# Graph attention kernel: destination terms of seven tiles gathered ahead of the barrier, first softmax batch of four tiles, buffers cleared by DVE

### What does this kernel compute?

```python
h = (x @ W).reshape(N, HEADS, HID)
a_src = jnp.sum(h * att_src, axis=-1)
a_dst = jnp.sum(h * att_dst, axis=-1)
e = jax.nn.leaky_relu(a_src[src] + a_dst[dst], NEG_SLOPE)
m = jax.ops.segment_max(e, dst, num_segments=N)
e = jnp.exp(e - m[dst])
s = jax.ops.segment_sum(e, dst, num_segments=N)
alpha = e / (s[dst] + 1e-16)
msg = alpha[:, :, None] * h[src]
out = jax.ops.segment_sum(msg, dst, num_segments=N)
...
h = gat_conv(x, src, dst, W1, att_src1, att_dst1, b1)
h = jax.nn.relu(h)
h = gat_conv(h, src, dst, W2, att_src2, att_dst2, b2)
h = jax.nn.relu(h)
return h @ fcW + fcb
```

### What was edited?

The destination gathers of tiles 0 to 6 leave the loop: they read a small copy of the first seven tiles (`att_start`), stored by SP with the first part of the table, and run at the end of the stage before, ahead of the barrier, for both layers. The first two batches of two tiles become one of four, the extra schedule of the first three batches is dropped, and the clearing of `near_h`, `near_q`, `x_plus`, `same`, `m_att` and the wide iota moves from GpSimd to DVE. ACT loads its table right behind the first barrier. Some buffers share memory for that.

```diff
-BATCHES = [(0, 2), (2, 2), (4, 3), (7, 3), ...
+BATCHES = [(0, 4), (4, 3), (7, 3), ...
+EARLY_BATCHES = 2
+EARLY_TILES = BATCHES[EARLY_BATCHES][0]
...
         def stage_of(b, stage):
-            if b < 3:
-                return ((-6, -5, -4, -3), (-4, -3, -2, -1), (-1, 0, 1, 1))[b][stage]
             return BATCHES[b][0] - 6 + stage
...
             def att_store(n, part):
...
+                if part == 0:
+                    sp.dma_start(att_start[n].rearrange("(t p) a -> p t a", p=P), att[n][:, 0:EARLY_TILES, :]).then_inc(att_first, 16)
...
+            def early_dst(n):
+                pool.wait_ge(att_first, 16 * (n + 1))
+                for t in range(EARLY_TILES):
+                    att_of(n, t, dst_ok, dst_att, att_start[n], start_end)
+
+            pool.wait_ge(hot_used, COUNT_STEPS)
+            pool.memset(src_att, 0.0)
+            pool.memset(dst_att, 0.0)
+            pool.drain()
+            early_dst(0)
             pool.drain().then_inc(phase, 1)
             pool.wait_ge(phase, 5)
-            pool.memset(src_att[:], 0.0)
-            pool.memset(dst_att[:], 0.0)
-            pool.memset(same[:], 0.0)
-            pool.memset(m_att[:], 0.0)
-            pool.memset(half_neg[:], -0.5)
-            pool.iota(iota_wide[:], ...)
-            pool.drain().then_inc(consts, 1)
...
                 for t in range(4):
-                    att_of(t, src_ok, src_att)
-                    att_of(t, dst_ok, dst_att)
+                    att_of(n, t, src_ok, src_att, att_rows[n], nodes_end)
                 if n == 0:
-                    pool.memset(near_h[:], 0.0)
-                    pool.memset(near_q[:], 0.0)
-                    pool.memset(x_plus[:], 0.0)
-                    pool.drain()
+                    pool.wait_ge(buffers_cleared, 1)
                 rows_of(0)
                 rows_of(1)
                 done = 4
...
                     for t in range(done, upto):
-                        att_of(t, src_ok, src_att)
+                        att_of(n, t, src_ok, src_att, att_rows[n], nodes_end)
                         if upto - done == 1:
                             power(i - 1)
-                        att_of(t, dst_ok, dst_att)
+                        if t >= EARLY_TILES:
+                            att_of(n, t, dst_ok, dst_att, att_rows[n], nodes_end)
                     done = max(done, upto)
                     rows_of(i + 4)
+                if n == 0:
+                    early_dst(1)
...
             act.wait_ge(phase, 5)
+            act.preload_act_table_set("natural_log_exp_and_others")
...
             dve.wait_ge(phase, 5)
+            dve.memset(near_h[:], 0.0)
+            dve.memset(near_q[:], 0.0)
+            dve.drain().then_inc(buffers_cleared, 1)
+            dve.memset(same[:], 0.0)
...
             dve.drain().then_inc(rows_made, 1)
+            dve.memset(x_plus[:], 0.0)
```

More of the change, by code:

```diff
@@ L45 @@
 SLOTS = 4
-BATCHES = [(0, 2), (2, 2), (4, 3), (7, 3), (10, 4), (14, 5), (19, 7)] + [(t, min(8, NT - t)) for t in range(26, NT, 8)]
+BATCHES = [(0, 4), (4, 3), (7, 3), (10, 4), (14, 5), (19, 7)] + [(t, min(8, NT - t)) for t in range(26, NT, 8)]
 LISTS = [(t, min(8, NT - t)) for t in range(0, NT, 8)]
@@ L122, in gnn_ffn_kernel @@
         att_rows = [dram(f"att_rows{n}", (NPAD, ATT)) for n in (1, 2)]
+        att_start = [dram(f"att_start{n}", (EARLY_TILES * P, ATT)) for n in (1, 2)]
         ps = [ctx.enter_context(nc.psum_tensor(f"ps{n}", [P, 1024], F32)) for n in range(4)]
@@ L170, in gnn_ffn_kernel @@
         half_step = sbw("half_step", [P, 1])
+        att_pair = sbw("att_pair", [P, 2 * 2 * 2 * BATCH_MOST * ATT])
+        src_att, dst_att = (att_pair[:, a:a + 4 * BATCH_MOST * ATT].rearrange("p (s c t a) -> p s c t a", s=2, c=2, a=ATT)
+                            for a in (0, 4 * BATCH_MOST * ATT))
+        hot_lo = att_pair[:, 0:PER_STEP * P].bitcast(BF16).rearrange("p (u n) -> p u n", n=P)
         ix_got = [sem("ix_got0"), sem("ix_got1")]
@@ L192, in gnn_ffn_kernel @@
         fcb_wide = stage[:, 2, 0:D]
-        att_rows_in = sbe("att_rows_in", [2 * KH + KD, P])
         prod = sbe("prod", [P, H])
+        att_rows_in = prod[0:2 * KH + KD, 0:P]
         wa_f = sbe("wa_f", [P, KH, 2 * HEADS])
@@ L202, in gnn_ffn_kernel @@
         before_me = sbe("before_me", [P, 1])
-        hot_lo = sbe("hot_lo", [P, 2 * PER_STEP, P], BF16)
         hot_hi = sbe("hot_hi", [P, 2 * PER_STEP, 2 * TT], BF16)
@@ L269, in gnn_ffn_kernel @@
         att_stored = sem("att_stored")
+        att_first = sem("att_first")
         early.close()
@@ L279, in gnn_ffn_kernel @@
         half_mask = sbg("half_mask", [P, HEADS])
-        src_att = sbg("src_att", [P, 2, 2, BATCH_MOST, ATT])
-        dst_att = sbg("dst_att", [P, 2, 2, BATCH_MOST, ATT])
         edge_terms = sbg("edge_terms", [P, 4, 2, CHAINS])
@@ L347, in gnn_ffn_kernel @@
         small_in = sem("small_in")
+        buffers_cleared = sem("buffers_cleared")
         rows_made = sem("rows_made")
@@ L829, in _, with fetch @@
                 pool.tensor_tensor(to_lo, staged(n, w), to_hi.bitcast(F32), ALU.subtract)
+            nodes_end = pool.to_reg(NPAD - 1)
+            halves_end = pool.to_reg(2 * NPAD - 1)
+            start_end = pool.to_reg(EARLY_TILES * P - 1)
+            def fetch(to, rows_of, index, end, got):
+                pool.indirect_dma_start(out=to, out_offset=None, in_=rows_of,
+                                        in_offset=bass.IndirectOffsetOnAxis(ap=index, axis=0),
+                                        bounds_check=end, oob_is_err=False).then_inc(got, 16)
@@ new lines, in att_of @@
+            def att_of(n, t, index, to, rows_of, end):
+                if not 0 <= t < NT:
+                    return
+                b = batch_of(t)
+                g, j = nth_batch(n, b), t - BATCHES[b][0]
+                if j == 0:
+                    if n == 0:
+                        pool.wait_ge(index_ready, (t + BATCHES[b][1] - 1) // 8 + 1)
+                    if g >= 2:
+                        pool.wait_ge(terms_packed, g - 1)
+                fetch(to[:, g % 2, 0, j, :], rows_of, index[:, 0, t, :], end, att_got[g % 2])
+                fetch(to[0:C1, g % 2, 1, j, :], rows_of, index[0:C1, 1, t, :], end, att_got[g % 2])
@@ L833, in _ @@
-            pool.memset(dst_att[:], 0.0)
-            pool.memset(same[:], 0.0)
-            pool.memset(m_att[:], 0.0)
-            pool.memset(half_neg[:], -0.5)
-            pool.iota(iota_wide[:], pattern=[[1, 2 * P]], base=0, channel_multiplier=0, allow_small_or_imprecise_dtypes=True)
-            pool.drain().then_inc(consts, 1)
-            nodes_end = pool.to_reg(NPAD - 1)
-            halves_end = pool.to_reg(2 * NPAD - 1)
-            def gat_layer(n):
[L843 to L860, removed]
@@ L912, in gat_layer @@
                     for t in range(done, upto):
-                        att_of(t, src_ok, src_att)
+                        att_of(n, t, src_ok, src_att, att_rows[n], nodes_end)
                         if upto - done == 1:
                             power(i - 1)
-                        att_of(t, dst_ok, dst_att)
+                        if t >= EARLY_TILES:
+                            att_of(n, t, dst_ok, dst_att, att_rows[n], nodes_end)
                     done = max(done, upto)
                     rows_of(i + 4)
+                if n == 0:
+                    early_dst(1)
+                    for b in range(EARLY_BATCHES):
+                        pool.wait_ge(att_got[nth_batch(1, b) % 2], 64 * tiles_in_slot(1, b) - 32 * BATCHES[b][1])
                 overfull(pool, n, overfull_tile)
@@ L1107, in _ @@
             gat_layer(1)
-            act.wait_ge(consts, 3)
-            act.preload_act_table_set("natural_log_exp_and_others")
+            act.wait_ge(consts, 2)
             act.wait_ge(to_log, 1)
@@ L1255, in _ @@
             pe.wait_ge(phase, 5)
-            pe.wait_ge(consts, 2)
             pe.wait_ge(rows_made, 1)
@@ L1720, in _ @@
             dve.wait_ge(phase, 5)
+            dve.memset(near_h[:], 0.0)
+            dve.memset(near_q[:], 0.0)
+            dve.drain().then_inc(buffers_cleared, 1)
+            dve.memset(same[:], 0.0)
+            dve.memset(m_att[:], 0.0)
+            dve.memset(half_neg[:], -0.5)
+            dve.tensor_copy(iota_wide[:, 0:P], iota[:])
+            dve.tensor_scalar(iota_wide[:, P:2 * P], iota[:], float(P), None, ALU.add)
             dve.wait_ge(small_in, 16)
@@ L1727, in _ @@
                 dve.tensor_tensor(fc_lo[:, k, D:D + EXPERTS], folded(k), fc_hi[:, k, D:D + EXPERTS].bitcast(F32), ALU.subtract)
-            dve.wait_ge(consts, 2)
             dve.tensor_scalar(row_int[:], part_no[:], C1 - 1, None, ALU.bitwise_and)
@@ L2071, in _ @@
             gat_layer(1)
-            dve.wait_ge(consts, 3)
+            dve.wait_ge(consts, 2)
             dve.tensor_scalar(work[:], gates[:], GATE_MIN, None, ALU.max)
```

### What does the profiler show before the change?

How to read it: one execution, slowest core, us unless ns; L and a number is a source line. 1 busy time by engine, 2 the same in 40 slices (tenths; PEclk the granted TensorE clock), 3 DMA queues, 4 the chain that set the end, 5 groups by cost and what they waited for, 6 DMA issues and landing times.

```text
span 3151.5 us, 52415 instructions
## 1 busy us (share of the span) xinstructions
PE 2741.9 (87%) x18191; PEld 2595.5 (82%) x18193; DVE 2241.9 (71%) x5798; ACT 1119.6 (36%) x2044; POOL 1478.6 (47%) x1473
## 2 busy tenths in 40 slices
PE   8999999489999999999999458998999995118998
PEld 8999999389999999999999457888888885117776
DVE  6887785567766666666665458888888885886662
ACT  2222222233333333333332134555555553102332
POOL 6760122674343444444210565666766621006776
PEclk9999999699999999999999678999999997559999
DMA  3343453234344343434442235566655655006887
GB/s 112 122 136 130 136 155 121 79 110 110 106 125 117 111 121 105 121 105 118 115 116 81 70 107 156 177 187 190 189 182 185 187 184 178 0 0 126 140 140 130
DMA packets 219825, 400.30 MB, mean 127 GB/s; under 512 B 95782, under 2 KB 96054, under 8 KB 219552
## 3 DMA queue, kind: packets, MB, share of 16 engines
q1 hardware_dynamic: 139152, 261.57, 26.1%
q0 software_dynamic: 80400, 135.28, 19.6%
HBM read 290.33 MB, written 145.82 MB: 138 GB/s over the span
## 4 chain that ended last, share of the span: by engine, by line
PE 55%; DVE 19%; issue 7%; POOL 7%; DVEq 6%; DMA 3%; ACT 2%; POOLq 1%; ACTq 0%; SPq 0%
PE ps L1275 10%; PE ps L1277 9%; PE ps L1276 9%; PE ps L1238 3%; PE ps L1240 3%; PE ps L1239 3%; PE ps L1302 3%; DVE act_lo L1896 2%; DVE gathered L1884 2%; POOL src_att L844 2%; POOL dst_att L844 2%; POOL out_dram L966 2%; DVE msg_lo L1861 1%; DVEq L1865 1%; PE ps L1316 1%
## 5 line engine op out<-in xcount | busy, mean ns | idle before, releaser
L1275 PE MATMUL ps<-w_hi,act_hi 128*128 128x344 f32 x1896 | 620.3, 327 | 0.0
L1277 PE MATMUL ps<-w_hi,act_lo 128*128 128x344 f32 x1896 | 606.0, 320 | 0.0
L1276 PE MATMUL ps<-w_lo,act_hi 128*128 128x344 f32 x1896 | 605.5, 319 | 0.0
L844 POOL DMA_INDIRECT near_h<-h_rows,src_ok x158 | 162.8, 1030 | 564.9 <-DVEq L1865 525.5
L844 POOL DMA_INDIRECT src_att<-att_rows,src_ok x316 | 308.2, 975 | 166.7 <-issue 95.6
L844 POOL DMA_INDIRECT dst_att<-att_rows,dst_ok x316 | 344.4, 1090 | 88.5 <-issue 88.5
L1289 PE MATMUL ps<-fc_hi,act_hi 128*128 128x256 f32 (+1 forms) x1264 | 368.7, 292 | 0.0
L1290 PE MATMUL ps<-fc_lo,act_hi 128*128 128x256 f32 (+1 forms) x1264 | 368.0, 291 | 0.0
L1291 PE MATMUL ps<-fc_hi,act_lo 128*128 128x256 f32 (+1 forms) x1264 | 366.4, 290 | 0.0
L1055 ACT ACTIVATE act_hi<-ps 128x1024 fp32r<-128x1024 f32 x158 | 161.2, 1021 | 576.6 <-PE ps L1302 569.9
L1275 PEld LDWEIGHTS ps<-w_hi,act_hi 128*128 128x128 f32 x1896 | 357.8, 189 | 1.5
(11 more groups left out here) (392 smaller groups left out, 6201.0 us busy)
## 6 DMA issues: line engine op xcount, KB each, us to landing
own<-h_rows SPq DMA_DIRECT2D x158, 512.0 KB
h_rows<-h_out SPq DMA_DIRECT2D x79, 512.0 KB, 3.0
h_rows<-result SPq DMA_DIRECT2D x79, 512.0 KB
x_in<-in_x_dram SPq DMA_DIRECT2D x78, 256.0 KB
x_plus<-in_x_dram SPq DMA_DIRECT2D x78, 256.0 KB
out_dram<-result SPq DMA_DIRECT2D x40, 256.0 KB, 2.7
xn_rows<-result SPq DMA_DIRECT2D x40, 256.0 KB, 4.1
out_dram<-bias_row SPq DMA_DIRECT2D x38, 256.0 KB, 3.9
```

The lines of the kernel that those rows point to most:

```text
L844: pool.indirect_dma_start(out=to, out_offset=None, in_=rows_of, in_offset=bass.IndirectOffsetOnAxis(ap=index, axis=0), bounds_check=end, o ...
L1275: pe.matmul(cols, act_hi[:, g % 2, a], w2_hi[:, k, w], start=(k == 0), stop=False)
L1276: pe.matmul(cols, act_hi[:, g % 2, a], w2_lo[:, k, w], start=False, stop=False)
L1277: mm = pe.matmul(cols, act_lo[:, g % 2, a], w2_hi[:, k, w], start=False, stop=(k == KH - 1))
```

### What were the times without the change?

| what | value |
|---|---|
| time, median of 3 (lowest to highest) | 3148.76 us (3148.06 to 3152.65) |
| profiled execution, its time and its span | 3153.27 us, 3151.5 us |
| busy over the span: PE, DVE, POOL, ACT | 87%, 71%, 47%, 36% |
| share of the last chain: PE, DVE, issue, POOL | 55%, 19%, 7%, 7% |
| first gather of layer 1, of layer 2 (start) | 565.67 us, 1753.99 us |
| first rows of neighbours of layer 1, of layer 2 (start of the gather) | 591.79 us, 1774.51 us |
| terms of the first batch added up on DVE, layer 1 and layer 2 (start) | 576.81 us, 1764.96 us |
| end of the first batch's shares on DVE (last row starts), layer 1 and 2 | 592.11 us, 1778.05 us |
| low part of the first message on DVE, layer 1 and layer 2 (start) | 601.22 us, 1787.15 us |
| table load of ACT ahead of the first exponential | 583.03 us, 1.28 us long |

### Faster or slower?

New time over old: 0.9895, so faster.

The changed kernel took 3115.85 us (median of 4, 3114.72 to 3119.68) against 3148.49 us (3148.06 to 3152.65): ratio 0.9895, 95% interval 0.9883 to 0.9907, 32.6 us less. Its profiled execution took 3116.64 us and spans 3114.5 us, 37.0 us less than the span before; the profiled execution of before was 4.8 us above its own median.

The account below looks back on a forecast made before the run. GpSimd's gather queue was taken to bound each layer's start, then PE in layer 1 and mostly DVE in layer 2. Gains of 17 + 14 = 31 us from 3148.8 gave 3118 us, range 3107 to 3130 in 8 of 10.

Parts of the forecast that it names:

- The bound: Start of each layer: GpSimd's queue of gathers; later PE in layer 1, mostly DVE in layer 2, so gains stay.
- Layer 2, 14 us predicted: Start of layer 2: rows of tile 3 at about 1802 instead of 1815.55 us, 14 us gained, not 18.
- Layer 1, 17 us predicted: Start of layer 1: PE's closed wait of 10.17 us and a first product about 7 us sooner, together 17 us.
- about 7 us sooner: Layer 1's first product, at 615.90 us: gains from no late rows, no second batch in between, no 1.28 us table load.
- The wait of 10.17 us: PE in layer 1: closes because the rows of tile 3 leave some 18 us earlier.
- about 613: Layer 1: start of the rows of tile 3 in us, some 18 us earlier than 631.43.
- the clearing cost nothing: DVE behind the barrier: the clearing falls into its wait for a load and costs nothing.
- the sum: Whole kernel: 17 us from layer 1 and 14 us from layer 2 make 31 us, giving 3118 us.
- The other side: Both layers: batch of four delays first shares, later gathers slip about 6 us, 3160 us; slower overall had chance 0.02.

### Why was the prediction right, and where it was not?

**The main cause.** The kernel is 32.6 us faster (3148.49 to 3115.85 us) mainly because fourteen destination gathers a layer moved from behind the barrier, where GpSimd's queue set the pace, to idle time ahead of it. With these gathers alone put back behind the barrier, and the batch of four, its steps and the clearing kept, the start of layer 1 was 13.8 us longer and that of layer 2 11.0 us: 24.8 of the 37.3 us by which the two starts became shorter between the two traces. That kernel took 3142.70 us, ratio 0.9991 (0.9982 to 1.0001), where the whole change has 0.9895 (0.9883 to 0.9907): by the times, too, the gathers make most of the gain. The clearing on DVE and the early table load alone are worth 7.5 us of the starts (3141.55 us, ratio 0.9981). The batch of four added to them, without early gathers, shortens the starts by another 5.0 us, but its median, 3142.70 us, shows no gain; some 3 us are given back from the 51st to the 71st tile of layer 2, which take 199.2 to 199.3 us in the four traces with the batch of four and 195.7 to 196.8 in the four without it.

**The bound was read rightly.** The prediction said that GpSimd's queue bounds the start of each layer, that layer 1 is bound by PE later, and that a gain at the starts stays. From the 21st tile of layer 1 to the first gather of layer 2 the kernels take 841.6 and 841.7 us: what layer 1 gained stays. From the 21st tile of layer 2 to the end they take 1101.5 and 1100.2 us.

**Layer 2, 14 us predicted, 14.8 measured.** The prediction said that GpSimd would have to wait at the rows of tile 2 until the first messages free their buffer, some 30 us behind the layer's first gather, and that the rows of tile 3 would then come 14 us earlier, not 18. The wait is there, 6.30 us, it ends 29.2 us behind the first gather, and the rows of tile 3 start 48.5 us after the first gather instead of 61.6, 13.1 us earlier. With early gathers for four tiles instead of seven, layer 2's start lost 2.2 us of 14.8: the last three tiles' gathers mostly fill that wait.

**Layer 1, 17 us predicted, 22.5 measured: one step was wrong in its reason, and the sizes were low.** The first product was to start about 7 us sooner; counted from the barrier it was 52.3 - 43.3 = 9.0 us. The wait of 10.17 us that PE has behind its first products was to close because the rows of tile 3 leave 18 us earlier. It closed, but early rows alone would have left most of it. With early gathers for tiles 0 to 3 and the old batches the rows of tile 3 started 52.8 us after the barrier, against 67.9 before and 48.1 in the changed kernel, and PE still waited 6.91 us, with no gather in the chain of that wait. With the whole change and only the batch of tiles 4 to 6 put back to its old steps, PE waited 6.53 us, layer 1 was 7.3 us longer and the kernel took 3125.43 us. With four tiles early, the old batches and the batch of tiles 4 to 6 alone at earlier steps, the wait was gone. The old steps had the shares of that batch found by DVE and turned by PE in one step, ahead of the last third of a product in PE's order. So some 3 us of the 10.17 were late rows (10.17 - 6.91), and the rest was the two stages in one step. The change dropped those steps along with the batches of two. The prediction read the diff's new schedule as a matter of when the first shares come, and gave its worth to the gathers.

That the rows of tile 3 in layer 1 came out as forecast, 613.19 us against about 613, was in part luck. The prediction left out that GpSimd runs earlier once it no longer clears buffers (with the clearing and the table load moved alone, these rows started 6.1 us earlier), and that it waits at the rows of tile 2 in layer 1 too (6.59 us); the two nearly cancel. On DVE the clearing cost nothing, as forecast: behind it DVE still waited 0.36 us for the load.

**What the sum left out.** 9.0 and 10.17 us make 19.2 of the 22.5 us. Most of the other 3.3 is PE's clock behind the wait. PE's windows (length, busy time and instructions, granted clock, DMA share, GB/s) of before, then of after:
```profile
645.00:655.00 10.00, 5.08 (x20) 0.50 0.19 53
655.00:665.00 10.00, 10.00 (x62) 0.96 0.24 44
```
```profile
645.00:655.00 10.00, 10.00 (x65) 1.00 0.25 58
655.00:665.00 10.00, 10.00 (x68) 1.00 0.65 182
```
Behind the 10.17 us of idle time PE came back at 0.50 of full speed, the level of 1.2 GHz, and its first matmuls took 0.49 us where they take 0.32 at 1.00. Eighteen of them started 0.29 us apart, where at 1.00 it is 0.16: some 2.3 us, an estimate from PE's timeline. Without the wait it ran on at 1.00, 2.4 GHz. The Trainium skill, "TensorE: Matmul & The Clock Gate", section "What's actually happening", has 1.2 GHz as the clock of an idle array; the 0.50 agrees.

**What is not settled.** The starts are 37.3 us shorter in the traces, the medians 32.6 us apart. Of the difference, 2.5 us are given back from the 51st to the 71st tile of layer 2 (196.75 us before, 199.24 after), where every trace with the batch of four is slower; why was not tried. The profiled execution of before was also 4.8 us above its median, and no second trace of it shows where. For the same reason the parts above are shares of the traces' 37.3 us and not of the 32.6.

**The other side**, that a batch of four delays the first shares and with them every gather of both layers by some 6 us (3160 us), did not come: from the barrier the first batch's terms were added up 11.7 us after it, at 576.78 us, against 13.3 us before, as they need eight gathers either way. The early gathers are part of that; with the batch of four and no early gathers the first product came 53.7 us after the barrier, later than the 52.3 of before, and layer 1 was still shorter because the wait behind it had gone.

### What carries over to other kernels?

Where one engine issues all gathers in order, look for those whose input exists before the barrier, and count only what lies ahead of the first consumer that waits: here four tiles' gathers brought most and three more 6.2 us in both layers. When a wait names an engine, follow its chain back through every engine before giving it to the late data at its start: two stages of a pipeline in one step cost PE a wait of 6.5 to 6.9 us here with the gathered rows already early. What it brings to part them depends on what stands ahead: 7.3 us of layer 1's start with the batch of four, 2.7 us with the batches of two, where the earlier third batch delayed the first product by 5.8 us. Parts of a change that only work together (a batch of four makes the first shares later without the early gathers, two slots let no more than two batches be gathered early) are priced by taking one away from the whole, not by summing what each brings alone. Compare the stretches far behind the changed one too: the batch of four gave back some 3 us late in layer 2.

### What did the runs show of the hardware?

A gather of attention terms costs GpSimd nearly the same with a list of 128 rows and with one of 32: 1.01 and 0.92 us in the timeline after, with 0.30 us of issue between. At these sizes the number of gathers counts far more than their rows; how many of the 32 stand for an edge the trace does not show.

The time of a gather on GpSimd is not its landing. The half rows of the sixth tile took GpSimd 2.00 us in the kernel with early gathers for four tiles instead of seven, and landed 6.26 us after their start. The Trainium skill, "Perfetto Trace Analysis", section "DMA Instruction — SWDGE (GPSIMD)", says that the profiler's end of such an instruction is the end of writing descriptors and not of moving data; the trace agrees, with 4.3 us between the two here.

Clearing 128 x 2048 floats took DVE 1.76 us and GpSimd 1.83 us. What the move to DVE bought was the place in the queue and not a faster clearing.
